# Three instead of seven row biases split in the prologue, and the high part of the weights made by ScalarE

### Which function is being tuned?

```python
x = _layernorm(x + L0(x, edge_index, edge_attr_64))      # edge message, segment_max, relu([x, maxes] @ W_mlp + b_mlp)
h = x
for _ in range(3):
    t = jnp.einsum('nd,kod->kno', h, W_et) + b_et[:, None, :]     # 4 edge types
    msg = t[etypes, src]
    a = jax.ops.segment_sum(msg, dst, num_segments=n_nodes)
    h = _gru_cell(a, h, W_ih, b_ih, W_hh, b_hh)
gate = jax.nn.sigmoid(jnp.concatenate([h, x], axis=1) @ i_w.T + i_b)
x = _layernorm(x + gate * (h @ j_w.T + j_b))
```

### Which lines change?

`R_NAMES` shrinks from seven names to the three of `ROW_BIASES`, so `brow`, `bres`, `bsum`, `bcut` and `bpart` are 384 wide and not 896, and the load takes only that part of the input. `bias_cols`, which nothing calls, goes. The copy `w_hi <- wt` moves from VectorE to a new ScalarE part of the same block, which waits for the three loads and adds 1 to `loaded`; VectorE waits for 49 before it makes `w_lo`.

```diff
-R_NAMES = ROW_BIASES + [f"et{k}" for k in range(KT)]
+R_NAMES = ROW_BIASES
...
-        def bias_cols(o, name):
-
-            k = R_NAMES.index(name) * P
-            return nc.tensor.matmul(o, bpart[:, k:k + P], ones[:, :], start=False, stop=True)
...
-                    sp.dma_start(brow[:, :], bias_rows.to_broadcast([PARTS, len(R_NAMES) * P])).then_inc(loaded, 16)
+                    sp.dma_start(brow[:, :], bias_rows[:, 0:len(R_NAMES) * P].to_broadcast([PARTS, len(R_NAMES) * P])).then_inc(loaded, 16)
...
+                @block.scalar
+                def _(act):
+
+                    act.wait_ge(loaded, 48)
+                    nc.scalar.activation(w_hi[:, :], wt[:, W3_FROM * P:(W3_FROM + len(W3_NAMES)) * P], ACT.Copy).then_inc(loaded, 1)
...
                     split = wt[:, W3_FROM * P:(W3_FROM + len(W3_NAMES)) * P]
-                    made_by(nc.vector.tensor_copy(w_hi[:, :], split))
-                    v.wait_ge(part, made[0])
+                    v.wait_ge(loaded, 49)
                     made_by(nc.vector.tensor_tensor(w_lo[:, :], split, w_hi[:, :].bitcast(F32), ALU.subtract))
```

### What did one profiled run look like?

One profiled execution on the slowest core, in us unless ns is written; L12 is line 12 of the kernel. 1 busy time (PEld: TensorE's weight loads), 2 busy tenths in 40 slices (PEclk: granted clock), 3 DMA queues, 4 the chain that ended last, 5 costly groups with the idle time before them and its releaser, 6 DMA issues. The chain is left out here.

```text
span 3086.1 us, 63576 instructions
## 1 busy us (share of the span) xinstructions
PE 2912.7 (94%) x14995; PEld 2180.1 (71%) x15190; DVE 2697.6 (87%) x6069; ACT 2316.2 (75%) x4363; POOL 2186.3 (71%) x2606
## 2 busy tenths in 40 slices
PE   4999999999999999999979999979999799999996
PEld 3777777777777777777757777757777666666674
DVE  5898999989898989899869999969999778888886
ACT  3888888888888888888867777757777556666664
POOL 4777777777777777777757777635545268888885
PEclk9999999999999999999989999989999999999998
DMA  3454444444444434443435666635555444444442
GB/s 72 109 141 113 130 125 127 122 131 124 119 137 110 137 117 128 125 129 123 130 109 149 167 169 168 168 112 167 166 170 168 142 120 126 141 126 135 131 134 78
DMA packets 366638, 408.50 MB, mean 132 GB/s; under 512 B 55067, under 2 KB 237889, under 8 KB 366422
## 3 DMA queue, kind: packets, MB, share of 16 engines
q1 hardware_dynamic: 316374, 332.96, 34.6%
q0 software_dynamic: 50176, 74.63, 12.4%
HBM read 216.99 MB, written 193.15 MB: 133 GB/s over the span
## 5 line engine op out<-in xcount | busy, mean ns | idle before, releaser
L1188 POOL DMA_INDIRECT g<-table,at_all x588 | 628.8, 1069 | 388.1 <-issue 171.1
L125 PE MATMUL bank<-h,wt 128*128 128x512 f32 x882 | 410.7, 593 | 0.2 <-DMA h<-state 0.2
L1363 DVE COPY_PREDICATED msg<-mask,bank 128x512 f32<-128x512 uint8 x441 | 323.9, 734 | 31.8 <-DVE msg L1363 12.6
L1258 ACT ACTIVATE bank<-bank,bs 128x512 f32<-128x512 f32 x441 | 275.2, 661 | 63.7 <-PE bank L133 60.5
L703 DVE SCALAR_TENSOR_TENSOR bank<-bank,bs,r 128x512 f32<-128x512 f32 x294 | 219.7, 747 | 82.3 <-ACT r L559 81.6
L503 POOL DMA_INDIRECT where<-rows_all,last_all x196 | 213.4, 1089 | 107.5 <-issue 84.8
L125 PE MATMUL bank<-x1T,wt 128*128 128x512 f32 x588 | 272.1, 599 | 0.7 <-ACT x1T L554 0.7
L131 PE MATMUL bank<-g_hi,w_hi 128*128 128x512 f32 x588 | 250.6, 426 | 19.3 <-DVE g_lo L1351 13.9
L497 POOL DMA_INDIRECT xd<-x_rows,dst_all x196 | 214.9, 1096 | 70.8 <-issue 70.8
L160 PE MATMUL bank<-wt,h 128*128 128x128 f32 x1568 | 254.6, 275 | 3.3 <-DVE h L732 0.8
L564 ACT ACTIVATE z<-bank,brz 128x512 f32<-128x512 f32 x294 | 201.2, 684 | 60.0 <-PE bank L125 51.9
(11 more groups left out here) (157 smaller groups left out, 8791.1 us busy)
## 6 DMA issues: line engine op xcount, KB each, us to landing
table<-hr SPq DMA_DIRECT2D x196, 256.0 KB, 2.9
h<-state SPq DMA_DIRECT2D x147, 256.0 KB
mask<-mask_d SPq DMA_DIRECT2D x147, 192.0 KB
xr<-x_rows SPq DMA_DIRECT2D x98, 256.0 KB, 4.0
table<-x1r SPq DMA_DIRECT2D x98, 256.0 KB
out_rows<-or SPq DMA_DIRECT2D x98, 256.0 KB, 2.9
state<-new_h SPq DMA_DIRECT2D x98, 256.0 KB, 2.3
table<-hrow SPq DMA_DIRECT2D x98, 256.0 KB, 2.4
```

What stands on the lines that cost most here:

```text
L125: return nc.tensor.matmul(o, w(name, rows), operand, start=first, stop=last)
L1188: nc.gpsimd.indirect_dma_start(out=g[u][:, c, :], out_offset=None, in_=tables[s][:, :], in_offset=bass.IndirectOffsetOnAxis(ap=column(at_a ...
L1258: nc.scalar.activation(to[:, :], bank[:, :], ACT.Identity, bias=b(f"et{kind}")).then_inc(e_ready, 1)
L1363: nc.vector.copy_predicated(msg[t.par][:, :], mask[t.par][:, kind - 1, :], spare(f"t{kind}", t)[:, :]).then_inc(laid, 1)
```

### How fast was the old version?

| What | Value |
|---|---|
| median of 3 runs | 3084.08 us (3080.79 to 3086.1) |
| the profiled execution: its own time, its span | 3088.18 us, 3086.1 us |
| mean granted TensorE clock | 0.984 of full speed |
| busy over the whole span | PE 94%, DVE 87%, ACT 75%, POOL 71% |
| 10 to 25 us: busy | DVE 13.06 us, ACT 0.97 us, PE 0, POOL 0.16 us |
| first instruction after the wait for the weights (L245) | starts at 10.85 us |
| stores of the prologue: the last is issued at 8.08 us, median issue to landing | 4.0 to 5.8 us |
| ScalarE copy to float32r, 128x512 (L581, second block) | 622 ns |

### What happened to the run time?

About level: a run takes 0.27% less time than it did.

| | before | after |
|---|---|---|
| median of 7 runs, us | 3084.2 (3080.79 to 3088.31) | 3078.35 (3073.01 to 3080.1) |
| ratio, 95% interval | 1 | 0.9973 (0.9964 to 0.9983) |
| profiled execution, span us | 3086.1 | 3073.7 |

The kernel is 0.27% faster: 8.3 us, with 5.2 to 11.1 us in the interval. The two medians differ by 5.85 us, which lies in the interval too.

The account below looks back on a forecast made before the run. VectorE's list in the prologue was taken to set the start of all later work; 4.1 us from narrower bias instructions and 0.82 us from the copy, together 4.95 us, gave 3079.1 us, between 3075.0 and 3083.5.

Parts of the forecast that it names:

- VectorE's list sets the start: Prologue: the second block's barrier follows VectorE's last instruction at 23.74 us, so what its list loses comes off all later work.
- The sizes of the terms: VectorE's prologue list: subtractions lose 1.6 us, multiply-adds 1.1, casts 1.1, the plain multiply 0.3; the weights' high copy 0.82.
- The smaller bias load as a thing without effect: Prologue: the smaller load lies in a wait, so no gain was counted for it.
- the earlier start reaches the end whole: Whole kernel: the 4.95 us gained in the prologue, 0.16% of the time, reach the end nearly whole.
- Later blocks are unchanged and simply begin earlier: Blocks behind the prologue: they stay unchanged and only begin earlier, with no gain of their own counted.
- The adverse case: Long blocks: earlier start or moved buffers change how gathers and stores meet, costing more than gained, 3092 us; slower 0.04.

### Why was the prediction right or wrong?

**What the change gained.** It made the kernel 0.27% faster (ratio 0.9973, 0.9964 to 0.9983; some 8.3 us) from two causes, the larger first. The prologue got shorter: block two starts 5.5 us earlier. And the last block, which was not touched, got faster, because VectorE's program lost one instruction: its 40 middle rounds take 474.59 us instead of 477.84. A pass of this loop is two rounds and a jump back; in the kernel before VectorE lost 0.117 us behind each jump, and every second round was a slow one of 12.04 us instead of 11.82.

**That VectorE's list sets the start: right.** The forecast held that the barrier waits for VectorE alone, so that what its list loses comes off the start of everything. The list went from 12.89 to 8.04 us, and TensorE's first product from 27.04 to 21.37 us.

**The sizes of the terms: right.** Forecast were 4.1 us for the narrower instructions and 0.82 us for the copy, 4.95 together; the list lost 4.85. The forecast speaks of eleven instructions that shrink; ten do, and its sum rightly prices ten. A subtraction went from 1.07 to 0.54 us, a multiply-add from 1.14 to 0.61, a cast from 0.61 to 0.35. ScalarE's copy was forecast to end near 13.7 us and ended at 11.48: its table load ran while the weights were still on the way, and the copy took 1.27 us. Either way it was off the path.

**The smaller bias load as a thing without effect: not decided.** The forecast took it to lie in a wait. The weights came at 10.21 us instead of 10.85, which added 0.6 us to the gain of these two executions. In two other kernels with the large load they came at 10.35 and 10.44 us, in those with the small one between 9.88 and 10.57, so the ranges overlap.

**That the earlier start reaches the end whole: right as far as the times can tell.** With only the three biases cut, the start moved by 4.67 us and the time by 4.0 us (1.2 to 6.5).

**"Later blocks are unchanged and simply begin earlier": this step failed.** It left 3.25 us of gain out of the sum and put the likeliest outcome within 0.2%. That the forecast 3079.1 us still came within 0.8 us of the measured median, 3078.35, is in part luck, as the two medians lie only 5.85 us apart where the ratio gives 8.3. The instructions of the later blocks are the same, but they stand one place earlier in VectorE's program, and this is not neutral. Near each jump back of the last block's loop VectorE lost 0.117 us at one place in its program, in the trace of before and in that of after (its sequencer's records stand that much further apart). Before, this place was between the wait for TensorE's product and the multiplication by the gate, `bank<-bank,fgate`, that it releases: VectorE idled 0.67 us there and not 0.55. After, it was one instruction further on, hidden behind the 0.70 us of that multiplication.

**Why 0.117 us lengthens the round.** In nearly every round TensorE waits for VectorE's `new_h`, and VectorE for TensorE's product `j` of it, so what VectorE loses between the two waits makes the round longer. The rows of before, first TensorE's and then VectorE's:

```profile
2692.21 0.38 PE L160 MATMUL bank<-wt,new_h 128*128 128x128 f32 x2 [0.49 <-DVE new_h L1429]
...
2694.21 1.05 PE L160 MATMUL bank<-wt,new_h 128*128 128x128 f32 x8
```

```profile
2687.95 0.16 DVE L1465 TENSOR_SCALAR fve<-fmv 128x4 f32<-128x4 f32 x1
...
2691.08 0.68 DVE L1429 TENSOR_TENSOR new_h<-ezh_,bank 128x512 f32<-128x512 f32 x1
...
2695.49 0.70 DVE L1436 TENSOR_TENSOR bank<-bank,fgate 128x512 f32<-128x512 f32 x1 [0.67 <-PE bank L160]
...
2699.91 0.22 DVE L1465 TENSOR_SCALAR fve<-fmv 128x4 f32<-128x4 f32 x1
```

From the end of VectorE's `new_h` to TensorE's first product of it 0.45 us pass, to the end of the product `j` another 3.05, to VectorE's multiplication 0.11, and through VectorE's list to the end of the next `new_h` 8.23. These add up to 11.84 us, the short round. In the rounds of before that begin with a jump the third term is 0.22 us, and the fourth 8.29, as the small `fve` took 0.22 us and not 0.16 there; why it did, no run isolated. That is 0.18 us for each pair of rounds, 3.6 us over 20 pairs; the measured 3.25 also holds the few long rounds of the changed kernel.

**GpSimd follows.** In the profile GpSimd looks like the engine that sets the pace: it has nine instructions in a round, mostly 0.2 to 0.3 us apart, and the chain that ended last runs along it. But in 490 us of the last block of before (41 rounds) TensorE's products waited for its gathers 6 times, 2.0 us in all, and its weight loads 11 times, 6.7 us. And its one instruction that isn't a DMA, `frs`, ends 0.90 us behind VectorE's `ezh_<-ez,h` in both kinds of rounds (0.896 to 0.902 in all 40 of before), and takes up what difference there is. Here is `ezh_` in a slow round of before:

```profile
2700.68 0.67 DVE L1408 TENSOR_TENSOR ezh_<-ez,h 128x512 f32<-128x512 f32 x1
```

And in a round of after:

```profile
2691.61 0.68 DVE L1408 TENSOR_TENSOR ezh_<-ez,h 128x512 f32<-128x512 f32 x1
```

`frs` ended at 2702.25 us (2700.93 + 1.32) and 2693.18 us (2692.08 + 1.10), each time 0.90 us after the end of that multiplication, though it had started 0.25 and 0.47 us behind its start. In the last block's first two rounds it started 0.44 us ahead of it and took 1.03 to 1.04 us. So the 1.32 us are a mark of VectorE's delay and not its cause. The Trainium skill, page "SBUF — State Buffer", section "SBUF: two separate sides", says that VectorE and GpSimd share a port pair: of a VectorE instruction with two SBUF inputs and a GpSimd one that reads SBUF, the one that starts first holds it for its whole length. The trace agrees: the end of `frs` is tied to `ezh_` where `ezh_` started first (0.90 us behind it), and not where `frs` did (it ended ahead of it, after 1.03 to 1.04 us). VectorE's list has no pauses there, though, so other instructions of it lie at fixed distances too, and no run took `ezh_` away.

**How it was shown.** The fill of a constant in the prologue was split in two, which costs 0.06 us ahead of a wait. In the changed kernel, whose VectorE program then has its old length, the slow rounds of 12.0 us came back (40 rounds 477.82 us) and the ratio was 0.9985 (0.9976 to 0.9994) instead of 0.9973. In the kernel before, whose VectorE program then is one instruction longer, they vanished (474.73 us), and it became faster than before by 0.12% (0.9988, 0.9979 to 0.9997), with nothing of the change in it. ScalarE's part alone gave 0.9985 with a start only 1.4 us earlier, for the same reason. With every buffer at its old place the full change gave 0.9975 and 474.14 us for the 40 rounds: the places of the buffers have no part in it. With the full change and VectorE kept busy until the old start, the 40 rounds were short too (474.45 us), at a ratio of 0.9993 (0.9985 to 1.0002).

**The adverse case**, that another start or other places cost 8 us through collisions of transfers, did not come. Starts between 18.4 and 24.2 us left the second block's length within 2.5 us, and the 40 rounds took either 474.1 to 474.8 us or 477.8 to 477.9, whatever the start.

**What stays open.** Without slow rounds the last block took 620 to 622.3 us, with them 625.1 to 626.2; 3.2 us of this are the 40 rounds, and the rest, which lies in the first and last rounds, varied by up to 3 us from trace to trace. The third and fourth blocks took 857 to 858 us in six of the eight traces and some 861 in two (the full change held back to the old start, and the full change with the split fill); no run isolated why. Why the pause sits where it does is open as well. The two traces of before and after also differ by 1.4 us in the second block, within its first 60 us. 1.1 us of it are six products of TensorE that took 3.82 us before and 2.74 after. The windows of that stage (busy time of each engine, then TensorE's granted clock, DMA share, GB/s), before and then after:

```profile
52.00:56.00 4.00, 1.82 (x11) 1.11 (x10) 2.25 (x4) 3.20 (x5) 3.20 (x3) 0.92 0.29 35
56.00:60.00 4.00, 4.00 (x10) 2.11 (x9) 2.20 (x4) 1.80 (x3) 3.06 (x3) 0.66 0.32 33
```

```profile
46.00:50.00 4.00, 1.11 (x8) 0.84 (x8) 1.73 (x3) 3.63 (x6) 3.08 (x4) 1.00 0.28 35
50.00:54.00 4.00, 3.96 (x19) 2.30 (x18) 2.96 (x5) 2.31 (x5) 3.09 (x4) 1.00 0.29 24
```

Before, the granted clock was at 1.2 GHz for part of this stage (0.92 and 0.66 of full speed on average), after TensorE had idled 2.1 us for a gather; after, it stayed at 2.4 GHz, though TensorE had idled 2.8 us at the same place. With ScalarE's part alone the second block was as long as before (1578.88 us), and with the full change held back to the old start it was short (1577.36 us). So this goes neither with the change nor with the start, and may be chance from one execution to the next; no run isolated it.

### What carries over to other kernels?

Work that a barrier waits for is worth its full duration, even 5 us at the start of 3084, and is priced well from rows of the same form at another width with the fixed cost taken off. But where a loop's critical chain passes through an engine just behind its jump back, adding or dropping a single instruction ahead of it can move the time by almost as much: here one instruction in the prologue, 2.4 ms before this loop, moved its 40 middle rounds by 3.1 to 3.2 us, 0.1% of the time. An engine that is never seen waiting need not set the pace either: see whether one of its instructions stretches with another engine's. Before a gain of this size is put down to an edit, see whether the rounds of the loops kept their length, and try the same edit with one idle instruction added.

### What did the runs show of the hardware?

- A pause of 0.117 us sits at one place behind the loop's jump back in VectorE's program and can move by one instruction when one is added or dropped in the prologue: between the wait and the instruction with the program of before (182 ns) and with the changed one plus one (183 ns), behind it with the changed one (146 ns to the next record and not 29). The kernel before with one more had it in neither gap (73 and 38 ns; whether it lay inside the wait, the records don't tell), nor had the changed one with four more (66 and 31 ns), and the rounds of both are the short ones. Each VectorE program that was as long as that of before had it in the first gap.
- The Trainium skill, page "Runtime: NRT & Kernel Launch", section "Instruction fetch mechanics", describes an instruction memory that is refilled in blocks in order, and a stall when a taken branch leaves the blocks at hand. That the wandering pause is such a fetch is an inference; the runs show only that it is tied to a place in the program.
- GpSimd's small `frs` took 1.04 us where it started ahead of VectorE's multiplication `ezh_<-ez,h`, and 1.10 or 1.32 us where it started behind it, ending 0.90 us after it each time, for the same 128x4 elements.
- A kernel that does more work was faster: a fill split in two, with nothing else changed, gave 0.9988 (0.9979 to 0.9997).
